# Graph attention and expert layers: a turned copy of the input, centred weights, and row scales applied at the copy from PSUM

## The diff under test

The host lays out a second copy of x, turned within each tile (`xt`), and the kernel loads both. The raw turned rows are projected with weights from which the mean of their columns is subtracted, so that the mean of a row drops out; the factor 1/std of a row is applied when the product is copied from PSUM. The query times the weights, and the bias, make one row that is added afterwards. For Q this row and the scale are applied by VectorE in a new step (`scaled_q`), ahead of the split into pieces. Nine Q tiles now come ahead of the loop, and four of its steps take two tiles each, where it was five and five.

```diff
-Q_FIRST, Q_TWICE = 5, 5
+Q_FIRST, Q_TWICE = 9, 4
+QB = 4
...
@@ gpsimd
+            c(pool.memset(less_mean[:, :], -1.0 / D))
...
-            pool.wait_ge(s_b, 64)
+            event("kv_row").wait(pool)
@@ vector
-            for i in range(3):
-                row_stats(i)
-                row_scales(i)
+            event("kv_means").wait(v)
+            for k in range(KC):
+                ins = v.tensor_tensor(w_kv[:, k, :], raw_kv[:, k, :], bank[0][:, :], ALU.add)
+            ins.then_inc(event("kv_weights").sem, 1)
+            row_stats(0)
+            row_scales(0)
+            row_stats(1)
+            row_scales(1)
+            event("kv_products").wait(v)
+            v.wait_ge(s_b, 64)
+            v.tensor_tensor(b_qkv[:, 0:2 * D], b_qkv[:, 0:2 * D], bank[1][:, :], ALU.add).then_inc(event("kv_row").sem, 1)
+            row_stats(2)
+            row_scales(2)
+
+            def scaled_q(t):
+                s_q.wait(v, t)
+                s_lo.wait(v, t - QB)
+                v.scalar_tensor_tensor(out=rest[:, t % QB, :], in0=q_bank(t), scalar=rstd[:, t:t + 1], in1=q_row[:, :], op0=ALU.mult, op1=ALU.add).then_inc(s_scaled.sem, 1)
 
             def rest_of_q(t):
                 s_high.wait(v, t)
-                s_lo.wait(v, t - 3)
-                v.tensor_tensor(rest[:, t % 3, :], q_bank(t), q3[:, t, 0:D], ALU.subtract).then_inc(s_rest.sem, 1)
+                v.tensor_tensor(rest[:, t % QB, :], rest[:, t % QB, :], q3[:, t, 0:D], ALU.subtract).then_inc(s_rest.sem, 1)
...
-            def pieces_of_q(first, end):
-                for t in range(first, end):
-                    rest_of_q(t)
-                    if t >= 1:
-                        low_piece(t - 1)
+            def pieces_of_q(end):
+                for t in range(end + 2):
+                    if 0 <= t - 2 < end:
+                        low_piece(t - 2)
+                    if 0 <= t - 1 < end:
+                        rest_of_q(t - 1)
+                    if t < end:
+                        scaled_q(t)
...
             dve_at["diag"] = c.n
+            row_stats(3)
...
             c(v.tensor_tensor(one_node, d_first, d_last, ALU.is_equal))
 
+            event("q_products").wait(v)
+            for k in range(KC):
+                v.tensor_tensor(w_q[k], raw_q[:, k, :], bank[0][:, 0:D], ALU.add)
+            v.tensor_tensor(q_row[:, :], q_row[:, :], bank[0][:, D:2 * D], ALU.add).then_inc(event("q_weights").sem, 1)
             for i in range(2):
                 ins = v.tensor_tensor(hop_f[:, i, 0:STEPS], one_node, link_f[:, i:i + STEPS], ALU.mult)
...
             def pieces_beside(p):
-                for t in q_tiles_at(p - 2) if p > 1 else (Q_FIRST - 1,) if p else ():
+                for t in q_tiles_at(p - 3) if p > 2 else ():
                     low_piece(t)
+                for t in q_tiles_at(p - 2) if p > 1 else ():
+                    rest_of_q(t)
                 for t in q_tiles_at(p - 1) if p else ():
-                    rest_of_q(t)
+                    scaled_q(t)
...
-            pieces_of_q(0, Q_FIRST)
+            pieces_of_q(Q_FIRST)
@@ sync
-                    sp.dma_start(x_run(t), A["x"][t * P:min(t + X_RUN, NODE_TILES) * P, :].rearrange("(t p) c -> p t c", p=P)).then_inc(s_x[i], 16)
+                    end = min(t + X_RUN, NODE_TILES)
+                    sp.dma_start(x_run(t), A["xt"][t * P:end * P, :].rearrange("(t p) c -> p t c", p=P)).then_inc(s_xt[i], 16)
+                for t in range(a, b, X_RUN):
+                    end = min(t + X_RUN, NODE_TILES)
+                    sp.dma_start(x_rows[:, t:end, :], A["x"][t * P:end * P, :].rearrange("(t p) c -> p t c", p=P)).then_inc(s_x[i], 16)
@@ scalar
-            def normed(t):
...
-            def enhance(t):
...
-                act.activation(kvq[:, t % NS, :], bank[3 + 2 * (t % 2)][:, :], ACT.Copy).then_inc(s_ev.sem, 1)
+                act.activation(kvq[:, t % NS, :], bank[3 + 2 * (t % 2)][:, :], ACT.Copy, scale=rstd[:, t:t + 1]).then_inc(s_ev.sem, 1)
...
             def high_piece(t):
-                s_q.wait(act, t)
-                act.activation(q3[:, t, 0:D], q_bank(t), ACT.Copy).then_inc(s_high.sem, 1)
+                s_scaled.wait(act, t)
+                act.activation(q3[:, t, 0:D], rest[:, t % QB, :], ACT.Copy).then_inc(s_high.sem, 1)
@@ tensor
-            def turn_x1(t):
...
             def project_q(t):
-                s_rest.wait(pe, t - 3)
+                s_scaled.wait(pe, t - 3)
                 for k in range(KC):
-                    pe.matmul(q_bank(t), x_tile(t)[:, k * P:(k + 1) * P], w_q[k], start=(k == 0), stop=False)
-                pe.matmul(q_bank(t), ones_b[0:3, :], bq3, start=False, stop=True).then_inc(s_q.sem, 1)
+                    ins = pe.matmul(q_bank(t), x_tile(t)[:, k * P:(k + 1) * P], w_q[k], start=(k == 0), stop=(k == KC - 1))
+                ins.then_inc(s_q.sem, 1)
...
+            for k in range(KC):
+                ins = pe.matmul(bank[0][:, :], less_mean[:, :], raw_kv[:, k, :], start=(k == 0), stop=(k == KC - 1))
+            ins.then_inc(event("kv_means").sem, 1)
+            event("kv_weights").wait(pe)
+            projections(0, 2)
+            event("qe_cols").wait(pe)
+            for k in range(KC):
+                ins = pe.matmul(bank[1][:, :], qe_cols[:, k, :], raw_kv[:, k, :], start=(k == 0), stop=(k == KC - 1))
+            ins.then_inc(event("kv_products").sem, 1)
...
             projections(ENDS_AT, NODE_TILES)
 
-            pe.wait_ge(s_w, 64)
-            pe.wait_ge(s_dve, dve_at["bq"])
+            pe.wait_ge(s_wq, 16)
+            for i, a in enumerate((less_mean[:, :].unsqueeze(1).to_broadcast([P, KC, P]), qe_cols[:, :, :])):
+                for k in range(KC):
+                    ins = pe.matmul(bank[0][:, i * D:(i + 1) * D], a[:, k, :], raw_q[:, k, :], start=(k == 0), stop=(k == KC - 1))
+            ins.then_inc(event("q_products").sem, 1)
+            event("q_weights").wait(pe)
             pe.wait_ge(s_dve, dve_at["firsts"])
@@ host
+    turned = np.ascontiguousarray(arrays["in_x"].reshape(NT, P, KC, P).transpose(0, 3, 2, 1)).reshape(NP, D)
+    arrays["in_xt"] = turned
```

More of the change, by code:

```diff
@@ L206, in build @@
         x3_table = dram("x3_table", (NP, ROW))
-        mv = sb("mv", [P, NT, 2])
         rstd = sb("rstd", [P, NT])
-        nmr = sb("nmr", [P, NT])
         early = sb("early", [P, 1])
@@ L216, in build @@
         identb = sb("identb", [P, P], BF16)
-        bias3 = sb("bias3", [3, 2, D], BF16)
+        bo3 = sb("bo3", [3, D], BF16)
+        q_row = sb("q_row", [P, D])
         ones_b = sb("ones_b", [P, P], BF16)
@@ L304, in build @@
         at[0] = 0
+        x_rows = carve(q3_flat, NODE_TILES * D).rearrange("p (t c) -> p t c", c=D)
+        raw_kv = carve(q3_flat, KC * 2 * D).rearrange("p (k n) -> p k n", k=KC)
+        raw_q = carve(q3_flat, KC * D).rearrange("p (k n) -> p k n", k=KC)
+        qe_cols = carve(q3_flat, KC * P).rearrange("p (k c) -> p k c", k=KC)
+        less_mean = carve(q3_flat, P)
+        assert at[0] <= NODE_TILES * 3 * D // 2
+        at[0] = 0
         x_again = carve(q3_flat, NT * D)
@@ L349, in build @@
         late = hotf[:, :, :, :].rearrange("p b u c -> p (b u c)")
-        xn_st = late[:, 8 * P:8 * P + 2 * D].rearrange("p (b c) -> p b c", b=2)
         at[0] = 3 * 4 * P
@@ L363, in build @@
         wv_flat = wv[:, :, :, :, :].rearrange("p b u h c -> p (b u h c)")
[L364 to L367, removed]
+        bo_s = carve(wv_flat, D)[0:3]
+        bo_h = carve(wv_flat, D, BF16).rearrange("p (i c) -> p i c", i=2)[0:3]
+        bo_m = carve(wv_flat, 2)[0:3]
         x_end = carve(wv_flat, D).rearrange("p (t c) -> p t c", t=1)
         w_q = [a[:, :, :].rearrange("p i c -> p (i c)") for a in (ends2, wgt)]
-        rest = carve(wv_flat, 3 * D).rearrange("p (s n) -> p s n", s=3)
+        rest = carve(wv_flat, QB * D).rearrange("p (s n) -> p s n", s=QB)
         dif3 = carve(wv_flat, 3 * NT).rearrange("p (i t) -> p i t", i=3)
@@ L450, in build @@
         s_x = [sem(f"s_part{i}") for i in range(len(X_PARTS))]
-        s_var, s_root, s_nmr = (Count(sem(n)) for n in ("s_var", "s_root", "s_nmr"))
+        s_xt = [sem(f"s_turned{i}") for i in range(len(X_PARTS))]
+        s_var, s_root, s_rstd = (Count(sem(n)) for n in ("s_var", "s_root", "s_rstd"))
+        s_wq = sem("s_wq")
         s_edges, s_w, s_b, s_rel, s_qe = (sem(n) for n in ("s_edges", "s_w", "s_b", "s_rel", "s_qe"))
@@ L454, in build @@
         s_stat = Count(sem("s_stat"))
-        s_xn, s_xt, s_enh, s_mm, s_ev, s_kv = (Count(sem(n)) for n in ("s_xn", "s_xt", "s_enh", "s_mm", "s_ev", "s_kv"))
-        s_q, s_high, s_rest, s_mid, s_lo = (Count(sem(n)) for n in ("s_q", "s_high", "s_rest", "s_mid", "s_lo"))
+        s_mm, s_ev, s_kv = (Count(sem(n)) for n in ("s_mm", "s_ev", "s_kv"))
+        s_q, s_scaled, s_high, s_rest, s_mid, s_lo = (Count(sem(n)) for n in ("s_q", "s_scaled", "s_high", "s_rest", "s_mid", "s_lo"))
         s_kst = [sem(f"s_kst{i}") for i in range(NS)]
@@ L717, in row_stats @@
```

(95 more changed lines are left out.)

## The program it belongs to

```python
def layernorm(x):
    return (x - mean(x)) / sqrt(var(x) + 1e-5)

n = layernorm(x)
enh = n + 0.1 * query_emb[None, :]
Q, K, V = (enh @ W + b for W, b in ((Wq, bq), (Wk, bk), (Wv, bv)))   # N x 256 each
scores = einsum("ehd,ehd->eh", Q[dst], K[src] + 0.2 * rel_w[edge_type]) / 8
w = softmax of scores over the edges of each dst
msgs = segment_sum(w * V[src], dst)          # V itself for nodes without edges
x = x + layernorm(msgs @ Wo + bo + n) * gamma + beta
x = x + two_best_of_16_experts(layernorm(x))
```

## Where the time went without the edit

| what | before |
|---|---|
| median of 3 runs | 1164.99 us (1164.43 to 1167.21) |
| profiled execution: its own time, its span | 1165.26 us, 1163.5 us |
| TensorE matmul busy | 1001.3 us, 86% |
| VectorE busy | 884.4 us, 76% |
| GpSimd busy | 716.0 us, 62% |
| ScalarE busy | 660.6 us, 57% |
| VectorE busy, 150 to 700 us | 526.63 of 550 us |

### One profiled run, no edit

One profiled execution on the slowest core, in us unless ns is written; L12 is line 12 of the kernel. 1 busy time (PEld: TensorE's weight loads), 2 busy tenths in 40 slices (PEclk: granted clock), 3 DMA queues, 4 the chain that ended last, 5 costly groups with the idle time before them and its releaser, 6 DMA issues.

```text
span 1163.5 us, 23319 instructions
## 1 busy us (share of the span) xinstructions
PE 1001.3 (86%) x6812; PEld 808.7 (70%) x6813; DVE 884.4 (76%) x1856; ACT 660.6 (57%) x2365; POOL 716.0 (62%) x717
## 2 busy tenths in 40 slices
PE   8987777787788788778878789868999999999997
PEld 3444555576566566656656566646999999999996
DVE  6666989999999999999999988996444444444442
ACT  5652478898898899889889765753111111111111
POOL 4546777777777777777777386523555554545653
PEclk9998989999999999999999989867999999999999
DMA  7247777887887788888878740275534446554332
GB/s 227 108 142 221 238 240 236 254 245 232 247 258 239 247 254 249 238 243 254 248 240 244 232 122 5 87 249 155 139 74 105 120 84 182 130 146 110 48 50 27
DMA packets 113870, 208.51 MB, mean 179 GB/s; under 512 B 20283, under 2 KB 65131, under 8 KB 113771
## 3 DMA queue, kind: packets, MB, share of 16 engines
q0 software_dynamic: 47488, 132.68, 41.3%
q1 hardware_dynamic: 60853, 72.95, 19.5%
q10 hardware_dynamic: 5430, 1.73, 0.6%
HBM read 184.75 MB, written 22.54 MB: 178 GB/s over the span
## 4 chain that ended last, share of the span: by engine, by line
PE 41%; DVE 23%; issue 14%; POOL 8%; DMA 6%; ACT 5%; DVEq 1%; SPq 0%; POOLq 0%; ACTq 0%; PEldq 0%
PE qe_ps L1925 15%; PE bank L1934 9%; POOL ring L633 8%; DVE ring L882 5%; DMA ring<-kv_table,src_idx 5%; PE bank L1925 5%; ACT wv L1505 3%; DVE acc L894 3%; DVE ring L876 3%; PE qe_ps L1653 2%; PE qe_ps L1842 1%; DVE score L888 1%; PE bank L1653 1%; PE qe_ps L1914 1%; PE bank L1777 1%
## 5 line engine op out<-in xcount | busy, mean ns | idle before, releaser
L633 POOL DMA_INDIRECT ring<-kv_table,src_idx x440 | 422.4, 960 | 153.5 <-issue 107.8
L1505 ACT ACTIVATE wv<-ring,wgt 128x64 f32<-128x64 f32 x1628 | 406.1, 339 | 1.3 <-PE bank L1777 0.5
L1736 PE MATMUL qe_ps<-q,hot_t 128*128 x1320 | 194.6, 284 | 98.1 <-DVE ring L882 96.7
L1736 PEld LDWEIGHTS qe_ps<-q,hot_t 128*128 128x128 bf16 x1320 | 118.5, 100 | 149.8 <-issue 130.9
L698 POOL DMA_INDIRECT out<-room,slot_i x64 | 117.4, 1834 | 157.3 <-DMA out<-room,slot_i 77.0
L1624 ACT ACTIVATE act<-qe_ps 128x512 f32<-128x512 f32 x64 | 38.2, 597 | 295.3 <-PE bank L1925 150.3
L1925 PEld LDWEIGHTS qe_ps<-xg_t,ring 128*128 128x128 f32 x1536 | 181.4, 192 | 5.5 <-issue 1.4
L1925 PE MATMUL qe_ps<-xg_t,ring 128*128 128x128 f32 x1536 | 182.0, 275 | 1.9 <-DVE ring L1234 1.1
L1777 PE MATMUL bank<-wv,hotf 128*128 128x260 f32 x588 | 161.4, 403 | 7.3 <-DVE acc L894 7.3
L876 DVE TENSOR_TENSOR ring<-ring,bank 128x1024 f32<-128x1024 f32 x110 | 133.8, 1216 | 21.4 <-DMA ring<-kv_table,src_idx 21.4
L882 DVE TENSOR_TENSOR ring<-ring,qe_ps 128x512 f32<-128x512 f32 x220 | 149.6, 681 | 0.4 <-issue 0.2
(11 more groups left out here) (337 smaller groups left out, 1405.9 us busy)
## 6 DMA issues: line engine op xcount, KB each, us to landing
ring<-in_w SPq DMA_DIRECT2D x48, 512.0 KB, 5.1
d_row<-d_rows SPq DMA_DIRECT2D x55, 256.0 KB, 4.5
t_row<-t_rows SPq DMA_DIRECT2D x110, 64.0 KB
ring<-kv_table,src_idx POOLq DMA_INDIRECT x440, 3.9
kv_table<-ring SPq DMA_DIRECT2D x25, 256.0 KB, 2.0
out<-acc SPq DMA_DIRECT2D x26, 128.0 KB, 1.7
x_table<-ring SPq DMA_DIRECT2D x26, 128.0 KB, 2.0
ring<-in_x SPq DMA_DIRECT2D x12, 256.0 KB, 8.8
```

The source lines that it names most:

```text
L633: pool.indirect_dma_start(ring[:, u, place(g) * D:(place(g) + 2) * D], None, kv_table, bass.IndirectOffsetOnAxis(ap=src_idx[:, 4 * g + u:4 ...
L1505: ins = act.activation(wv[:, g % WV_N, u, h, 0:HD], v_rows(g)[:, u, h * HD:(h + 1) * HD], ACT.Copy, scale=w[:, col:col + 1])
L1736: ins = pe.matmul(q_ps[p % AHEAD][:, u * D:(u + 1) * D], hot_t[:, p // 4 % HB_N, hot_cols(p, u)], tile_of(q3, q_tiles[p % 4])[:, k * D:(k ...
```

## Measured

The kernel now needs 1.3% more time.

| what | before | after |
|---|---|---|
| median | 1166.1 us (1164.43 to 1168.34, 4 runs) | 1180.53 us (1180.31 to 1183.5, 4 runs) |
| ratio | | 1.0132, 95% interval 1.0113 to 1.0151 |
| profiled execution: its own time, its span | 1165.26, 1163.5 us | 1180.44, 1178.7 us |
| PE, ACT busy | 1001.3, 660.6 us | 995.1, 640.6 us |
| DVE, POOL busy | 884.4, 716.0 us | 892.9, 726.8 us |

The ratio is worked out from the runs by itself and is not the quotient of the two medians, which is 1.0124; the same holds for the ratios further down.

A forecast was written before the change was run, and what follows sets the result against it. TensorE was taken to set the pace until about 75 us, VectorE from 91. A 4.5 us later loop start plus 3 us of added operations made +7.5, taken as +6 for overlap: 1171 us, range 1161 to 1179.

The forecast's parts named there:

- the time would be set by when VectorE enters the loop: Start of the edge loop: from 91 us VectorE sets the pace, and its later entry loses 4.5 us.
- gathers in place would not help: Edge loop: rows gathered earlier bring no gain, as VectorE itself is late; no size given.
- a ring of about 2.0 us: Split of the first Q tiles: VectorE and ScalarE alternate, about 2.0 us a round, ten rounds ending near 102.
- the projections would end 3 to 5 us earlier: TensorE ahead of the edge loop: projections end some 3 to 5 us earlier, little of it reaching the loop.
- the 25 transpositions saved (5.5 us): TensorE ahead of the loop: the change takes away 25 transpositions, 5.5 us.
- 3.4 us of new products: TensorE: added products for means and query cost 3.4 us, at 1.72 a pair.
- the doubled input: Loads ahead of the projections: twice the input to load, listed as an addition with no time given.
- TensorE alone to set the pace: Before the edge loop: TensorE sets the pace until about 75 us, each node tile costing 0.22 and 1.72 us.
- VectorE waits for the Q weights and its preparation comes behind them: VectorE before the Q pieces: waits for Q weights until about 72, then prepares; pieces start near 82 to 83.
- the loop would begin at 102 us: Start of the edge loop: ten rounds of Q pieces end near 102, where the old loop started at 91.26.
- 3 us of added operations: Inside the edge loop: 16 tiles with three operations replace 20 with two, eight more of about 0.4, 3 us.
- as if it had begun at 97.5: Old edge loop: started at 91.26 but idled about 6.3 us, so a start near 102 loses 4.5 us.

## Looking back

### Why the prediction was right in direction and too small

The change made the kernel 14.4 us slower (1180.53 for 1166.1 us). The main cause is that VectorE, whose program is in one order, reaches the edge loop at 107.7 us in place of 91.3, and nothing later makes it good: the first reduction of the loop is 13.25 us late and the last, 560 us on, 13.68. Two holds make up most of it. One is the ring between VectorE and ScalarE in the split of the nine first Q tiles: with the low piece alone moved one round back, the split took 12.6 us in place of 17.8 and the ratio to the kernel before fell from 1.0132 to 1.0081. The other is the second load of x, which makes the projections late: with that load alone left out (the scales of the rows are then not the reference's), the loop started 6.2 us sooner and the ratio fell to 1.0062. With both edits the ratio was 1.0038 and the loop started 11.2 us sooner, at 96.5: of 0.0132 the two take 0.0094, 11 us of the 1166.8 that the kernel before took beside them, and 0.0038 stays, 4.4 us by the ratio and 3.6 by the medians.

- That the time would be set by when VectorE enters the loop, and that gathers in place would not help: right. With the low piece moved and the second load left out the steps of the loop followed each other without a wait, and the two gains added.
- That each round of the first Q tiles is a ring of about 2.0 us: right, 1.94 us, with 0.79 us of waiting for ScalarE's middle copy in each. With the low piece moved one round back a round took 1.30 us.
- **That the projections would end 3 to 5 us earlier: wrong, and this is the step that failed.** They ended at 81.1 us in place of 74.9. The forecast set the 25 transpositions saved (5.5 us) against 3.4 us of new products, which by itself makes 2.1, named the doubled input without a price, and took TensorE alone to set the pace. In the changed kernel TensorE stood 3.06 us until the scales from the second copy of x let ScalarE empty a bank, and behind this wait two tiles took 3.27 and 2.13 us in place of 1.72 each. So VectorE had the counts of edges at 30.2 us in place of 27.0, and finished the tables that TensorE needs for the products with the selection at 55.7 in place of 49.8. With the second load left out it had the counts at 25.3 and finished the tables at 49.9, and the projections ended 6.2 us sooner. A wait of TensorE of 1.24 us for a slot of the table of K and V lies behind the counts and ahead of a longer wait for VectorE, so it is not on this path. The DMA engines were full (a busy share of 1.0 or more) until about 30 us, and until about 20 us before the change and with one load; whether the order of the loads or their bytes made the scales late, no run separates.
- That the products with the selection would cost what they did: not considered. TensorE reached them at 51.3 us, level with before (51.4), then stood 4.48 us for VectorE's tables and took 9.20 us in place of 6.07: against the kernel before, the lateness of the projections arises here. With the second load left out TensorE reached them at 45.0 us, so the forecast gain was there, but it then stood 4.97 us and took 8.77, and the projections ended at 74.8, as before the change. VectorE's last statistics now stand among these tables. Putting them back ahead of the tables did not end the wait (4.1 us, with or without the second load): without that load VectorE then needed 23.8 us from the counts to the tables, near the 22.8 of before, and TensorE was there sooner. With this move beside the two edits the ratio was 1.0013 (0.9997 to 1.0029), which the runs tell neither from 1 nor clearly from 1.0038. Both steps lie on one path: the load makes the tables late, and the wait for the tables keeps what TensorE saved from counting. No run took this hold away, and how much of the 4.4 us it is stays open.
- That VectorE waits for the Q weights and its preparation comes behind them: the wait was there, 6.28 us, but held nothing by itself. With those products ahead of the last four projections the wait went, a wait for the load of a row of destinations and slower operations beside GpSimd took its place, and the ratio was 1.0125.
- That the loop would begin at 102 us with 3 us of added operations in it: the start was 107.7. The old loop began at 91.26 but then stood some 6.3 us for rows and TensorE, as if it had begun at 97.5. Against this that is 10.2 us, not 4.5; with the 3 us it makes 13.2, and the last reduction was 13.7 us late. So the sum lacked the late projections, 6.2 us late where it had them 3 to 5 us early, and the time fell just outside the range (1180.53, range to 1179). That it fell so near is luck in part: the Q weights were there at 82.9 us and not at 72, but the preparation behind them took 7.0 us in place of 11.5, and the split 17.8 us in place of 20.

### What to carry to other kernels

Less work on the engine that looks busiest is worth what the next wait leaves of it: here TensorE lost 25 transpositions and finished 6.2 us later, because it then waited for a second input and for tables that VectorE makes in an order of its own. Price a doubled load by the row that waits for its last consumer in program order, and look whether the DMA engines are full where it is added. Where two engines hand one item back and forth in fixed orders, count a round by the longest path through both: one more item in flight took the round from 1.94 to 1.30 us.

### What the runs showed of the hardware

**TensorE's clock.** In the changed kernel TensorE's granted clock was 1.00 from 31.2 to 51.3 us. TensorE then stood for 4.48 us; from 55.7 to 60.0 us the granted clock was 0.50, the 1.2 GHz level, and the 16 products took 9.20 us in place of 6.07. A wait of TensorE so cost more than its length, here 3.1 us more. The wait of 3.06 us was followed by a mean clock of 0.59 from 23.8 to 27.0 us. With the second load left out that wait was 1.47 us, and the clock behind it was 1.00. The Trainium skill, "TensorE: Matmul & The Clock Gate", section "What's actually happening", says that the throttled state is the default and activity releases it; the rows agree.

**VectorE beside GpSimd.** The last statistics of the changed kernel, four small operations of 11 columns, in VectorE's timeline, and below them GpSimd's adds in its own:

```profile
40.19 1.28 DVE L730 TENSOR_TENSOR wv<-acc 128x11 f32<-128x11 f32 x1
41.39 1.30 DVE L731 TENSOR_TENSOR wv<-acc 128x11 f32<-128x11 f32 x1
42.73 1.20 DVE L732 SCALAR_TENSOR_TENSOR wv<-wv 128x11 f32<-128x11 f32 x1
43.96 0.17 DVE L733 SCALAR_TENSOR_TENSOR rstd<-wv 128x11 f32<-128x11 f32 x1
```

```profile
36.48 7.42 POOL L618 TENSOR_TENSOR ring<-ring 128x512 f32<-128x512 f32 x6 [0.18 <-POOL rel_by_step L628]
```

While GpSimd adds (36.48 to 43.90, 1.24 us each), an operation of VectorE with two inputs takes as long as one of those adds; 0.06 us after the last of them it takes 0.17. The Trainium skill, "SBUF — State Buffer", section "SBUF: two separate sides", says that such an operation and one of GpSimd that reads SBUF share a pair of ports, which one of them holds for a whole instruction while the other stands; the rows agree. So moving adds of GpSimd in time moves the price of VectorE's work beside them, as the run with the products of the Q weights ahead of the last four projections showed: an operation of 512 columns took 1.64 us beside an add and 0.69 without.

**SyncE's queue.** From the timeline of SyncE, before and then after:

```profile
18.17 20.88 SPq L1314 DMA_DIRECT2D kv_table<-ring  x11
```

```profile
0.79 0.45 SPq L1309 DMA_DIRECT2D ring<-in_xt  x1
...
6.65 5.41 SPq L1312 DMA_DIRECT2D q<-in_x  x4
...
25.47 13.86 SPq L1346 DMA_DIRECT2D kv_table<-ring  x8
```

Issuing a load cost SyncE 0.45 us at first and 1.35 us (5.41 for four) once several were under way, and with thirteen more loads the first store of K and V came at 25.5 us and not at 18.2. GpSimd had the first tile ready at about 19.5 us (18.1 before), so some 6 us of this is SyncE's. ScalarE then waited until 30.46 us for the store that freed a slot of the table, and that is where TensorE's wait of 1.24 us came from.
